# A state-space scan and a masked cross attention: C rows spread by DMA, the mask added as -1e9 on TensorE

### What is the reference?

```python
# six residual layers x = x + f(layernorm(x)); the first two are touched by the change
# 1: selective scan, 256 channels (2 x 128 partitions), 16 states
ssm_in = x_conv @ W_xproj.T            # dt (1), B (16), C (16) per token
deltaA = exp(delta[..., None] * A)
deltaB_u = delta[..., None] * B_ssm[:, :, None, :] * x_conv[..., None]
h = dA * h + dBu;  y = einsum('bds,bs->bd', h, c)       # for each token
y = (y + x_conv * D) * silu(z)         # z: the gates;  return y @ W_out.T
# 2: cross attention on 154 context rows, 16 heads of 8
scores = einsum('bhqd,bhkd->bhqk', q, k) * SCALE
scores = where(mask == 0, -1e9, scores)
attn = silu(scores)                    # silu, not softmax
out = einsum('bhqk,bhkd->bhqd', attn, v)
# then: mixture of 8 experts, linear attention, softmax cross attention, experts
```

### Which lines change?

- The C rows are no longer spread by TensorE and copied by ScalarE. ScalarE copies the 32 rows of a half once to `c_rows`, SyncE stores them in DRAM, and one broadcasting transfer for each p writes two of them to all 128 partitions of `cbc`, which has three buffers instead of two. Four weight loads are issued between the first of these.
- The key transfers are 16 instead of 32: `kz` holds all 160 keys, and `kz_last` is gone.
- The mask is no longer multiplied into the weights after the Silu (24 instructions, three for each unit, on VectorE and GpSimd). Instead -1e9 or 0 is added to the scores in PSUM, by a bf16 matmul with an identity ahead of each bank's score matmuls, and the masks' terms are made by GpSimd in the loop, in two parts, not in the prologue.
- The gates of the second half are computed by TensorE in the loop (p = 9), copied by ScalarE, and their Silu comes after the loop.
- The edge additions come after the second scan of a step instead of between the two; four of the softmax attention's preparatory units move one step earlier.

The diff, cut to its core:

```diff
@@ sync (SyncE: transfers) @@
+            def store_rows(b):
+                sp.wait_ge(s["rows_copied"], b + 1)
+                sp.dma_start(c_dram[b], c_rows[:, :]).then_inc(s["rows_stored"], 16)
+            def spread_c(p):
+                b, i = divmod(p, PAIRS)
+                if i == 0:
+                    sp.wait_ge(s["rows_stored"], 16 * (b + 1))
+                if p >= C_BUFS:
+                    sp.wait_ge(s["hc_ready"], p - C_BUFS + 1)
+                sp.dma_start(cbc[:, p % C_BUFS].rearrange("p k t -> p (k t)"),
+                             c_dram[b, NS + 2 * i:NS + 2 * i + 2].rearrange("(o k) t -> o (k t)", o=1)
+                             .to_broadcast([P, 2 * S])).then_inc(s["c_ready%d" % (p % C_BUFS)], 16)
+            store_rows(0)
+            for p in range(C_BUFS):
+                spread_c(p)
+            for n, pk in enumerate(("soft", "moe0", "linatt", "moe1")):
+                load(pk)
+                spread_c(C_BUFS + n)
+            store_rows(1)
+            spread_c(C_BUFS + 4)
             sp.wait_ge(s["xk_low"], 1)
             for slot, (_, k) in enumerate(SLOTS):
+                spread_c(C_BUFS + 5 + slot)
                 for j in range(2):
                     at = SLOT * slot + HD * j
-                    rows = slice(DK * j, DK * (j + 1))
-                    sp.dma_start(kz[at:at + HD, j], kparts[rows, k, 0:P]).then_inc(s["xk_slots"], 16)
-                    sp.dma_start(kz_last[at:at + HD, :, j, :], kparts[rows, k, P:KPAD]).then_inc(s["xk_slots"], 16)
+                    sp.dma_start(kz[at:at + HD, j], kparts[DK * j:DK * (j + 1), k, :]).then_inc(s["xk_slots"], 16)
@@ gpsimd @@
-            pool.wait_ge(s["ld_mask"], 32)
-            nc.gpsimd.tensor_scalar(keep[:, :, :, :], mask_i[:, :, :, :], 0.0, 0.0, ALU.is_equal,
-                                    ALU.is_equal).then_inc(s["keep_ready"], 1)
+            def mask_terms(b):
+                pool.wait_ge(s["ld_mask"], 32)
+                nc.gpsimd.tensor_scalar(masked[:, :, b, :], mask_i[:, :, b, :], 0.0, MASKED_SCORE, ALU.is_equal,
+                                        ALU.mult).then_inc(s["masked_ready"], 1)
             masked_rows(0)
...
+                if p == PAIRS + 1:
+                    mask_terms(0)
+                if p == PAIRS + 3:
+                    mask_terms(1)
-            mask_unit(0, 1, pool, nc.gpsimd)
             norm(1, 1)
-            for g in range(1, G):
-                mask_unit(g, 1, pool, nc.gpsimd)
-            norm(2, 0)
-            for g in range(G):
-                mask_unit(G + g, 1, pool, nc.gpsimd)
             nc.gpsimd.memset(tails[:, :, :, KR:32], 0.0).then_inc(s["pads_zeroed"], 1)
             nc.gpsimd.memset(vaug[:, :, :, :], 0.0).then_inc(s["zeroed"], 1)
...
+            norm(2, 0)
@@ vector @@
                 scan(p, 0)
-                if PAIRS <= p + 1 < NB * PAIRS:
-                    add_edges(p + 1)
...
                 scan(p, 1)
+                if PAIRS <= p + 1 < NB * PAIRS:
+                    add_edges(p + 1)
...
-            mask_unit(0, 0, dve, v)
             mixed(1)
             moments(1, 1)
-            mask_unit(0, 2, dve, v)
             scaled(1, 1)
-            mask_weights(1)
-            mask_weights(2)
             outputs(0, 0)
             split_queries(1)
-            mask_weights(3)
             outputs(0, 1)
...
-            mask_weights(G)
-            mask_weights(G + 1)
-            for g in range(2, G):
-                mask_weights(G + g)
-                outputs(1, g - 2)
-            outputs(1, G - 2)
-            outputs(1, G - 1)
             weigh_half(2, 0, 0, 0)
+            outputs(1, 0)
             weigh_half(2, 0, 0, 1)
+            for g in range(1, G):
+                outputs(1, g)
@@ scalar @@
+            def rows_copied(b):
+                act.wait_ge(s["ssm_psum"], b + 1)
+                if b == 0:
+                    act.wait_ge(s["rest_ready"], 1)
+                else:
+                    act.wait_ge(s["rows_stored"], 16)
+                a.copy(c_rows[:, :], ps[0:32, BC_BANK[b], 0:S]).then_inc(s["rows_copied"], 1)
...
             gates(0)
-            gates(1)
             load_exp_tables()
...
-                rows_c(p)
+                if p == PAIRS + 1:
+                    act.wait_ge(s["z_psum"], NB)
+                    a.copy(zs[:, 1].rearrange("p a t -> p (a t)"), ps[:, GATE_BANK[1], :]).then_inc(s["z_copied"], 1)
...
-            a.activation(warm[:, :], sq_shift[:, 0:1], ACT.Silu)
+            gates(1)
             query_sums(0)
@@ tensor @@
-                if p + 1 < NB * PAIRS:
-                    rows_c(p + 1)
...
                     skipped(1)
+                    pe.wait_ge(s["su_ready"], SOFT_AT.index(PAIRS) + 1)
+                    gates(1)
@@ tensor: scores(b, g) @@
+                    n = 2 if i < 2 else 1
+                    mm(ps[:, bank, 0:n * S].rearrange("p (j t) -> p j t", j=n), identb[:, :],
+                       masked[:, i // 2, b:b + 1, :].to_broadcast([P, n, S]), stop=False, skip_group_check=True)
                     if i < 2:
                         for k in range(2):
                             h = 4 * g + 2 * i + k
-                            ins = mm(ps[:, bank, half_cols(k)], kz[:, h % 2, h // 2, :], q_slots[:, b, h // 2, :],
-                                     skip_group_check=True)
+                            ins = mm(ps[:, bank, half_cols(k)], kz[:, h % 2, h // 2, 0:P], q_slots[:, b, h // 2, :],
+                                     start=False, skip_group_check=True)
                     else:
                         for k in range(2):
                             hp = 2 * g + k
-                            ins = mm(ps[64 * k:64 * k + 64, bank, 0:S], kz_last[:, hp].rearrange("p j k -> p (j k)"),
-                                     q_slots[:, b, hp, :], skip_group_check=True)
+                            for j in range(2):
+                                at = 64 * k + 32 * j
+                                ins = mm(ps[at:at + 32, bank, 0:S], kz[:, j, hp, P:KPAD], q_slots[:, b, hp, :],
+                                         start=False, skip_group_check=True)
                     ins.then_inc(s["xs_psum"], 1)
@@ tensor: values(b, g) @@
-                pe.wait_ge(s["xm_ready0"], 2 * (n + 1))
-                pe.wait_ge(s["xm_ready1"], n + 1)
+                pe.wait_ge(s["xa_ready"], 3 * (n + 1))
```

More of the change, by code:

```diff
@@ L54 @@
 LARGEST_LOG = 81.8
+MASKED_SCORE = -1e9
 WARM_START, WARM_ROWS, WARM_COPY, WARM_NORM, WARM_GATHER = 10, 1, 2, 9, 4
@@ L85 @@
 B_BANK = (0, 6)
-C_BANK = 1
+C_BUFS = 3
 DA_BANK = (2, 3)
@@ L125 @@
 SOFT_UNITS = SOFT_KEYS + SOFT_VALUES + SOFT_OUTS + SOFT_RESTS
-SOFT_AT = (5, 6, 7, 8, 11, 12, 13, 14, 15)
+SOFT_AT = (5, 6, 7, 8, 10, 11, 12, 13, 14)
 SOFT_BANK = [7] * len(SOFT_AT) + [0, 1, 0]
@@ L182, in build @@
         valid = sb("valid_tile", [P, TILES])
-        keep = sb("keep", [P, 2, NB, S], BF16)
+        masked = sb("masked", [P, 2, NB, S], BF16)
+        identb = sb("identb", [P, P], BF16)
         pickb = sb("pickb", [P, 32], BF16)
@@ L211, in build @@
         hst = sb("hst", [P, NS, DH, S])
-        cbc = sb("cbc", [P, 2, 2, S])
+        cbc = sb("cbc", [P, C_BUFS, 2, S])
+        c_rows = sb("c_rows", [32, S])
+        c_dram = nc.dram_tensor("c_dram", (NB, 32, S), F32).ap()
         hc = sb("hc", [P, 2, 2, DH, S])
@@ L230, in build @@
         q_slots = sb("q_slots", [P, NB, HP, S], BF16)
-        kz = sb("kz", [P, 2, HP, P], BF16)
-        kz_last = sb("kz_last", [P, HP, 2, 32], BF16)
+        kz = sb("kz", [P, 2, HP, KPAD], BF16)
         vp = sb("vp", [P, 2, H * 32])
@@ L356, in normalise, with c_landed @@
                               ALU.mult).then_inc(s["weights_ready%d" % (n >= POOL_WEIGHTS)], 1)
+        def c_landed(eng, p):
+            eng.wait_ge(s["c_ready%d" % (p % C_BUFS)], 16 * (p // C_BUFS + 1))
         def weighed(eng, n):
@@ L380, in _, with load @@
                 sp.dma_start(x_res[:, b * TT:(b + 1) * TT, :], xv[:, b * TT:(b + 1) * TT, :]).then_inc(s["ld_x%d" % b], 16)
-            for pk in ("first", "inner", "mixer", "xatt", "soft", "moe0", "linatt", "moe1"):
+            def load(pk):
                 sp.dma_start(w[pk]["all"][:, :], pack_d[pk]).then_inc(s["ld_" + pk], 16)
+            for pk in ("first", "inner", "mixer", "xatt"):
+                load(pk)
+                if pk == "inner":
+                    sp.dma_start(valid[:, :], valid_d).then_inc(s["ld_valid"], 16)
@@ L424, in masked_rows @@
             def masked_rows(b):
-                pool.wait_ge(s["xc_ready"], DH * (b + 1))
                 pool.wait_ge(s["ld_valid"], 16)
[L428 to L431, removed]
+                for dh in range(DH):
+                    pool.wait_ge(s["xc_ready"], DH * b + dh + 1)
+                    ins = nc.gpsimd.tensor_tensor(
+                        xcm[:, b, dh].rearrange("p (t c) -> p t c", c=P), xc[:, b, dh].rearrange("p (t c) -> p t c", c=P),
```

(28 more changed lines are left out.)

36 lines of the change are left out of this document (8 added, 28 removed).

### What does the profiler show before the change?

One profiled execution on the slowest core, in us unless ns is written; L12 is line 12 of the kernel. 1 busy time (PEld: TensorE's weight loads), 2 busy tenths in 40 slices (PEclk: granted clock), 3 DMA queues, 4 the chain that ended last, 5 costly groups with the idle time before them and its releaser, 6 DMA issues.

```text
span 195.6 us, 2792 instructions; the slowest of 8 cores (191.3 to 195.6 us)
## 1 busy us (share of the span) xinstructions
PE 164.2 (84%) x905; PEld 97.2 (50%) x905; DVE 138.9 (71%) x290; ACT 108.3 (55%) x282; POOL 78.7 (40%) x77
## 2 busy tenths in 40 slices
PE   7689475799798659999785988789989999789992
PEld 2268351235454425554442944256456796345940
DVE  4757999999999999976797249766972006346445
ACT  3149996955976448897658077104826440139200
POOL 1117236749977665673532019702342000018010
PEclk9979889699999996999999699789999999999999
DMA  5899950000000000021003000000000000000000
GB/s 79 224 325 336 313 205 3 2 0 8 16 16 15 12 0 3 0 65 44 0 2 96 15 0 0 3 0 0 2 0 3 0 0 3 0 0 3 0 0 15
DMA packets 6894, 8.85 MB, mean 45 GB/s; under 512 B 2912, under 2 KB 5728, under 8 KB 6624
## 3 DMA queue, kind: packets, MB, share of 16 engines
q1 hardware_dynamic: 6880, 8.68, 15.2%
HBM read 7.24 MB, written 0.07 MB: 37 GB/s over the span
## 4 chain that ended last, share of the span: by engine, by line
PE 36%; DVE 21%; issue 18%; ACT 13%; POOL 8%; DMA 2%; POOLq 0%; DVEq 0%; SPq 0%; ACTq 0%
PE ps L1417 34%; DVE hst L746 6%; POOL hc L504 3%; ACT ps L1174 3%; DMA x_res<-x 2%; ACT att L1316 2%; DVE xn L610 1%; PE ps L1425 1%; ACT hst L1304 1%; DVE relu_u L880 1%; DVE att L372 1%; POOL rstd L417 1%; POOL att L355 1%; DVE dbu L756 1%; DVE hc L975 1%
## 5 line engine op out<-in xcount | busy, mean ns | idle before, releaser
L504 POOL TENSOR_TENSOR hc<-hst,cbc 128x1024 f32<-128x1024 f32 x14 | 33.0, 2360 | 18.4 <-DVE hst L746 18.4
L1417 PE MATMUL ps<-hc,w_first 128*128 128x512 f32 x64 | 33.5, 652 | 2.6 <-POOL hc L504 2.6
L1174 ACT ACTIVATE ps<-delta,acol 128x256 f32<-128x256 f32 x64 | 27.2, 472 | 7.0 <-DVE hst L746 6.9
L417 POOL TENSOR_TENSOR rstd<-veps,mhalf 128x2 f32<-128x2 f32 x10 | 7.1, 713 | 56.8 <-DVE veps L605 56.8
L746 DVE TENSOR_TENSOR_SCAN hst<-ps,hst,dbu 128x512 f32<-128x512 f32 x16 | 20.2, 1275 | 1.1 <-ACT ps L1174 1.1
L731 DVE TENSOR_TENSOR dbu<-du,ps 128x1024 f32<-128x1024 f32 x16 | 19.4, 1218 | 1.4
L746 DVE TENSOR_TENSOR_SCAN hst<-ps,dbu 128x512 f32<-128x512 f32 x16 | 19.1, 1212 | 0.0
L1417 PE MATMUL ps<-parts 128*128 128x512 bf16 x63 | 17.7, 419 | 1.2 <-DVE parts L618 1.2
L1417 PEld LDWEIGHTS ps<-hc,w_first 128*128 128x128 f32 x64 | 11.7, 200 | 13.9 <-issue 9.3
L1417 PE MATMUL ps<-parts,pickb 128*128 128x256 bf16 x64 | 11.0, 281 | 7.6 <-ACT cbc L1187 7.5
L1417 PEld LDWEIGHTS ps<-parts,pickb 128*128 128x128 bf16 x64 | 5.8, 102 | 14.1 <-ACT cbc L1187 9.5
(11 more groups left out here) (229 smaller groups left out, 350.7 us busy)
## 6 DMA issues: line engine op xcount, KB each, us to landing
w_soft<-pack_soft SPq DMA_DIRECT2D x1, 2060.0 KB, 16.7
w_xatt<-pack_xatt SPq DMA_DIRECT2D x1, 1041.0 KB, 11.9
q_slots<-qparts SPq DMA_DIRECT2D x16, 64.0 KB, 2.6
w_linatt<-pack_linatt SPq DMA_DIRECT2D x1, 897.0 KB, 19.5
w_moe<-pack_moe SPq DMA_DIRECT2D x1, 588.0 KB, 18.0
w_moe<-pack_moe SPq DMA_DIRECT2D x1, 580.0 KB, 19.7
w_mixer<-pack_mixer SPq DMA_DIRECT2D x1, 552.0 KB, 7.8
w_inner<-pack_inner SPq DMA_DIRECT2D x1, 512.0 KB, 6.0
```

The lines of the kernel that those rows point to most:

```text
L417: nc.gpsimd.tensor_tensor(rstd[:, b, :], veps[:, b, :], mhalf[:, :], ALU.pow).then_inc(s["rstd_ready"], 1)
L504: nc.gpsimd.tensor_tensor(hc[:, p % 2], hst[:, 2 * i:2 * i + 2], cbc[:, p % 2].rearrange("p k (o t) -> p k o t", o=1) .to_broadcast([P, 2, ...
L1174: ins = a.activation(ps[:, DA_BANK[k], dh * S + dh:(dh + 1) * S], delta[:, b, dh, dh:S], ACT.Exp, scale=acol[:, dh, n:n + 1])
L1417: return nc.tensor.matmul(out, lhsT, rhs, start=start, stop=stop, **kw)
```

### How fast was the old version?

| | |
|---|---|
| median of three runs | 198.52 us |
| profiled execution, its own time | 197.34 us |
| span of its slowest core (core 7) | 195.6 us |
| TensorE matmul busy | 164.2 us (84%) |
| VectorE busy | 138.9 us (71%) |
| ScalarE busy | 108.3 us (55%) |
| GpSimd busy | 78.7 us (40%) |
| chain that ended last | PE 36%, DVE 21%, issue 18%, ACT 13%, POOL 8%, DMA 2% |

### What happened to the run time?

The kernel now needs 2.6% less time.

The changed kernel took 193.37 us (median of four executions, 192.96 to 194.12), the kernel before on the same chip 198.73 us (198.01 to 199.31): ratio 0.9736, 95% interval 0.9691 to 0.9781, 5.4 us faster. In some executions the cores of one die show a lower granted clock and take longer: a time given alone is the median of all executions, a ratio uses the others alone, and for the run with only the edge additions moved, of which one such execution is left, no ratio is given. Every run was compared with the kernel before on its own chip.

A forecast was written before the change was run, and what follows sets the result against it. The prediction took VectorE to bound the start and scan loop, and the masks to be on the cross attention's path, with TensorE busy nearly throughout. It took 0.8 + 0 + 3.8 = 4.6 us off 198.5: 193.9 us, range 190.5 to 197.5.

The forecast's parts named there:

- The start: From the split of the B and C rows to the first scan, removing GpSimd's mask conversion gives back 0.8 us.
- The C rows: Scan loop: removing ScalarE's copies and TensorE's spreads buys at most VectorE's 1.1 us wait; broadcasts should land in time.
- The two mask conversions: Now in the scan loop, they may slow VectorE by about as much as its 1.1 us wait for ScalarE.
- The loop: Scan loop, VectorE the limit: the wait saved and the slowing by mask conversions about cancel, counted as 0.
- The masks' removal: Cross attention: masks hold back norm and scaling in the first half, outputs in the second; some 3 us off each.
- The mask matmuls: Cross attention: 24 added on busy TensorE, 7.6 us without overlap, about half falling into waits; cost put at 2.5 us.
- The net of the cross attention: Both halves together, removed masks less the added mask matmuls: 3.5 to 4 us gained, 3.8 us in the sum.
- The rival: Cross attention: all mask matmuls on the path, 7.6 us; loop: late C broadcast, 1 us; 200.3 us, chance 0.08 for slower.

### Why was the prediction right in its time and wrong in two of its parts?

**The time.** 193.9 us was forecast (190.5 to 197.5), 193.37 us measured, ratio 0.9736 (0.9691 to 0.9781). That it came so close is luck: two errors, of 2.3 and 2.5 us, cancelled in it, and part of what was gained is TensorE's clock, which the forecast doesn't have.

**The main cause of the outcome.** The edge additions, eight small VectorE instructions in the scan loop, moved behind the second scan of a step. Alone, in the kernel before, this shortened the scan loop by 1.7 us (64.40 to 62.69 us; 1.8 us without one core of each kernel that lost 2.7 to 3 us in one step), and putting them back into the changed kernel made the loop 1.94 us longer and took the kernel from a ratio of 0.9736 to 0.9948. That is most of the 2.26 us by which the loop shrank; the mean span shrank by 4.25 us. The start gave 0.69 us. The exchange of the masks gave 1.3 us: the three stages of the cross attention took 35.24 us before and 33.97 us after. Nearly all of these 1.3 us are TensorE's granted clock. Before, it fell to 0.50 between the two halves on all eight cores, after a wait of TensorE for an output copy behind VectorE's mask products, and that stretch took 3.9 to 4.2 us; after the change, and in the kernel before with the mask products left out, it took 2.57 us on all eight. Against this 1.6 us stands a fall in the first half, 1.6 us on five of eight cores after the change and 1.45 us on one before. By the cores whose clock held, what was gained elsewhere is 0.1 us: 1.1 us more ahead of the second norm, 0.9 us less in the first half (9.69 to 8.80 us), 0.3 us less in the last part of the second (11.79 to 11.45 us).

**The start: right.** The step was that the mask conversion slows VectorE beside it and that its removal gives 0.8 us. From the split of the rows to the first scan it gave 0.69 us. The subtraction and the cast ahead of it fell by 1.38 us together on core 7, more than the 0.84 us forecast, but ScalarE, with a new 0.34 us copy of the C rows, now ends last there.

**The C rows: right in the sum, in part by luck.** They were put at nothing for the loop, since ScalarE's copies and TensorE's spreads lay in VectorE's shadow. With them put back into the changed kernel, by matmul and a 0.58 us copy in each step, the loop took 62.00 against 62.14 us. But the shadow was not whole: on cores that lost no step the loop took 61.8 us with the C rows put back and 61.2 us without, so the transfers gained 0.6 us. It was lost again on six of eight cores, where one step took 0.8 to 1.5 us longer, because TensorE's granted clock fell there, to 0.50 to 0.83, and the B rows came late (VectorE waited 0.9 to 1.6 us for them); with the C matmuls back only one core lost such a step. The two mask conversions, which were to cost VectorE about as much as the waits, cost nothing: the steps beside them took 4.68 and 3.69 us with them, 4.69 and 3.69 us without.

**The loop: wrong.** The step that failed is "I count 0 for the loop". It gained 2.26 us. VectorE was rightly taken as the limit, but its work was taken as fixed: the move of the edge additions was not costed at all. The groups by line had the answer: eight additions of two numbers for each partition at 316 ns on the mean (core 7), where most took 0.14 us and single ones, on core 0, 1.07, 0.65 and 0.60 us. The two that were followed end when a GpSimd product ends. Moved behind the second scan, all took 0.135 us.

**The masks' removal: near in its sum, wrong in its second half.** 3 us in each half was forecast, as the products hold back the norm and the outputs; 2.8 and 2.3 us were measured with the products left out of the kernel before. The second number is made of other things than was said: 2.0 us for the products as such, 1.6 us for the fall of the clock between the halves, and 1.3 us back for GpSimd's memset, which then fell on the third layer's scaling.

**The mask matmuls: right in size, not in its working.** Forecast 2.5 us, measured 2.4 us when they were left out of the changed kernel, 2.0 us of it in the second half, where VectorE and ScalarE wait for TensorE. The forecast took 7.6 us as the whole and let half of it fall into waits, which leaves 3.8 us; 2.5 us has no reason beside it. And 382 ns is how long one matmul is in flight: in the trace the next one starts 0.22 us behind it (118.16, 118.38, 118.60 us), so three take some 0.6 us and the eight units 4.8 us, not 7.6.

**The net of the cross attention: wrong.** The step that failed is "net 3.5 to 4 us"; it was 1.3 us. The forecast subtracted the mask matmuls from the removed products and took everything else to move up as it was. The removed products gave 5.0 instead of 6 us, the mask matmuls took 2.4 us, and 1.3 us more was lost to two things. The query transfers did not come earlier by as much as the loop's end: the first mask matmul waited 0.93 us for them on core 7, and the stretch ahead of the second norm, 1.1 us longer in all, is 0.5 us longer even without mask matmuls (4.57 to 5.04 us). And the clock fell in the first half. GpSimd's memset of 1.80 us moved up onto VectorE's scaling of the second norm, which took 1.98 us (1.42 us before, beside a mask product; 0.60 us alone), and after this pause of TensorE five cores were granted 0.50; with the memsets placed later the first half took 7.42 instead of 9.80 us at 1.00 on all eight cores, but they then fell on the next scaling, five cores had the fall there, and the second half took 21.08 instead of 18.58 us. The memset itself is not in the 1.3 us, as it costs about as much in the kernel before with the products left out. The Trainium skill, SBUF — State Buffer, section "Who interferes with whom", says that VectorE's `tensor_scalar` can use both port pairs and then excludes GpSimd, or is blocked by it, for a whole instruction; the trace agrees with 1.98 us beside the memset and 0.60 us alone.

**The rival.** It had all mask matmuls on the path (7.6 us) and late C broadcasts. They cost 2.4 us, and in the changed kernel no wait of VectorE or GpSimd in the loop ended with a C broadcast.

### What carries over to other kernels?

Where VectorE is the limit, look for small instructions on it whose mean is far above their shortest: they cost as much as what GpSimd has in flight, and a place under a long scan or behind it is worth more than taking work off engines in the shadow. When instructions are removed from a queue, ask what slides up into their place: here memsets slid onto the scaling that a whole stage waited for. Measure a removal in both kernels, the old work left out of the old and the new work left out of the new, and see whether the two numbers add up to the change. Here 5.0 and 2.4 us left 1.3 us over, and only the comparison of cores with a whole and with a fallen clock showed where it was.

### What did the runs show of the hardware?

- An addition of 128x2 numbers took 0.135 us, and up to 1.08 us where a GpSimd product with SBUF inputs was in flight; it ended within 0.02 us of the product's end (56.02 and 56.00 us).
- GpSimd's memset slowed VectorE's scaling from 0.60 to 1.98 us, though a memset reads nothing; a GpSimd product beside it made it 1.42 us.
- A pause of TensorE can cost more than itself. With the mask products, and a wait of TensorE behind them, all eight cores were granted 0.50 in the stretch that followed and took 3.9 to 4.2 us for it; with the products left out none was, and all took 2.57 us. The Trainium skill, TensorE: Matmul & The Clock Gate, section "What's actually happening", says that the array's clock has two levels and that activity holds the upper one; a granted clock of 0.50 on five cores after the wait for the 1.98 us scaling, and of 1.00 on the same stretch with the scaling at 0.60 us, agrees. Why some cores fall and others with the same program don't, no run here settles.
- With the C rows spread by transfers and 32 C matmuls taken away, six of eight cores had one step with 0.8 to 1.5 us more, with the matmuls back one; which of the two does it, no run here separates.
- 16 broadcasting transfers of 256 KB landed 4.8 us after their issue (median), in step with a loop of 3.6 to 5 us a step, with three buffers.
